# A gated two-layer transformer block with routed experts: row loads of expert tiles moved from GpSimd's gathers to SyncE's plain transfers

**Profile.** How to read it: one execution, slowest core, us unless ns; L and a number is a source line. 1 busy time by engine, 2 the same in 40 slices (tenths; PEclk the granted TensorE clock), 3 DMA queues, 4 the chain that set the end, 5 groups by cost and what they waited for, 6 DMA issues and landing times.

```text
span 4290.3 us, 116724 instructions
## 1 busy us (share of the span) xinstructions
PE 3535.7 (82%) x40304; PEld 2591.1 (60%) x40305; DVE 2908.6 (68%) x8203; ACT 2416.9 (56%) x4313; POOL 2571.4 (60%) x3001
## 2 busy tenths in 40 slices
PE   3888989989989988899888888888889758988820
PEld 2566666666666666666666666666666536766620
DVE  4577777777777777777777777777777656556643
ACT  3566666666666666666666666666666434544410
POOL 5466666666666666666666666666666564247756
PEclk9899999999999999999999999999999879999965
DMA  3433333333333333333333333333333134457755
GB/s 97 110 89 88 88 88 89 88 88 89 92 89 93 91 90 88 88 88 89 89 89 89 89 89 89 89 89 89 89 93 81 50 127 144 147 180 249 253 186 191
DMA packets 275358, 462.35 MB, mean 108 GB/s; under 512 B 38262, under 2 KB 130188, under 8 KB 274572
## 3 DMA queue, kind: packets, MB, share of 16 engines
q1 hardware_dynamic: 237196, 345.98, 28.7%
q0 software_dynamic: 37632, 109.10, 8.6%
HBM read 255.72 MB, written 180.36 MB: 102 GB/s over the span
## 4 chain that ended last, share of the span: by engine, by line
POOL 32%; issue 31%; PE 17%; DVE 9%; DMA 5%; ACT 4%; SPq 1%; POOLq 1%; ACTq 0%; DVEq 0%
POOL prob L681 16%; PE ps L1149 4%; PE ps L1163 3%; PE ps L910 3%; POOL key_stack L768 3%; POOL slot_rows L702 3%; DMA query_stack<-queries_laid_out 2%; POOL hid L694 2%; POOL key_rows L715 1%; POOL rstd L671 1%; PE ps L1136 1%; DMA queries_laid_out<-Q_l 1%; ACT xn L1231 1%; DVE negmax L1477 1%; PE ps L900 1%
## 5 line engine op out<-in xcount | busy, mean ns | idle before, releaser
L681 POOL TENSOR_TENSOR prob<-prob 128x512 f16<-128x512 f32 x1024 | 1208.8, 1189 | 170.8 <-ACT prob L1217 168.3
L1477 DVE TENSOR_REDUCE negmax<-ps 128x4 bf16<-128x512 f32 x1024 | 701.3, 685 | 618.8 <-PE ps L849 614.1
L1215 ACT ACTIVATE prob<-ps,lnP 128x512 f32<-128x512 f32 x1024 | 702.1, 686 | 232.4 <-PE ps L879 231.0
L1217 ACT ACTIVATE prob<-ps,lnP 128x512 f16<-128x512 f32 x1024 | 706.6, 690 | 0.0
L900 PE MATMUL ps<-V_h,prob 128*128 128x17 f16 x8192 | 468.5, 172 | 43.0 <-DVE mT L1482 32.0
L900 PEld LDWEIGHTS ps<-V_h,prob 128*128 128x128 f16 x8192 | 417.4, 97 | 112.8 <-issue 38.1
L849 PE MATMUL ps<-key_stack,query_stack 128*128 128x128 f16 x4096 | 410.8, 225 | 25.1 <-DMA query_stack<-queries_laid_out 13.0
L876 PE MATMUL ps<-mT,pick 128*128 128x128 bf16 x4096 | 412.4, 225 | 14.6 <-ACT prob L1217 13.8
L900 PE MATMUL ps<-V_l,prob 128*128 128x17 f16 x4096 | 408.9, 171 | 0.0
L879 PE MATMUL ps<-query_stack,key_stack 128*128 128x256 f16 x2048 | 407.1, 282 | 0.0
L689 POOL TENSOR_TENSOR x_after_c<-att,x_after_b 128x256 f32<-128x256 f32 x128 | 93.0, 726 | 486.5 <-DVE att L1465 486.5
(11 more groups left out here) (281 smaller groups left out, 9381.8 us busy)
## 6 DMA issues: line engine op xcount, KB each, us to landing
query_stack<-queries_laid_out SPq DMA_DIRECT2D x384, 128.0 KB, 4.1
key_stack<-keys_laid_out SPq DMA_DIRECT2D x192, 256.0 KB, 3.9
ydram<-x_ln SPq DMA_DIRECT2D x144, 256.0 KB
x_ln<-in_x SPq DMA_DIRECT2D x32, 512.0 KB, 3.7
ctx_in<-in_ctx SPq DMA_DIRECT2D x32, 512.0 KB, 3.6
queries_laid_out<-Q_h SPq DMA_DIRECT2D x64, 256.0 KB, 2.1
queries_laid_out<-Q_l SPq DMA_DIRECT2D x64, 256.0 KB, 2.4
x_in<-in_x SPq DMA_DIRECT2D x32, 512.0 KB, 5.4
```

Of the source, the lines that this page charges most:

```text
L681: pool.tensor_tensor(PL[:, v % 4, :], P32[:, v % 4, :], PH[:, v % 4, :], ALU.subtract)\
L1215: act.activation(P32[:, v % 4, :], src, ACT.Exp, bias=lnP[:, :], scale=scale)\
L1217: act.activation(PH[:, v % 4, :], src, ACT.Exp, bias=lnP[:, :], scale=scale)\
L1477: dve.tensor_reduce(negmax[:, k % 2, 4 * r:4 * r + 4], ps[:, SQ, :].rearrange("p (c k) -> p c k", c=4), AX, ALU.max, negate=True).then_inc ...
```

**Old kernel.**

- median of three runs: 4289.99 us
- lowest, highest: 4284.78, 4290.77 us
- the profiled execution's own time: 4292.15 us
- its span: 4290.3 us
- busy: TensorE, VectorE, ScalarE, GpSimd: 3535.7, 2908.6, 2416.9, 2571.4 us
- mean granted TensorE clock: 0.929

**Task.**

```python
x = x + tanh(g_xattn[0]) * attention_0(layernorm(x), ctx)          # 16 heads
x = x + tanh(g_ffn[0])   * top1_experts(layernorm(x))
x = x + tanh(g_xattn[1]) * attention_1(layernorm(x), ctx)
# the last part, xf = layernorm(x) as (16384, 256):
shared_out = silu(xf @ sw1) * (xf @ sw3) @ sw2
s = sigmoid(xf @ router_w.T)
_, topk_idx = top_k(s + router_bias, 2)                            # 2 of 8 experts
gates = s_sel / (s_sel.sum(axis=1) + 1e-09)
h = gelu(einsum('nd,edh->neh', xf, ew1)); y = einsum('neh,ehd->ned', h, ew2)
routed_out = einsum('ned,ne->nd', y, comb)                         # comb holds the gates
x = x + tanh(g_ffn[1]) * (shared_out + routed_out)
```

**Patch.** The row load of a tile becomes a plain transfer on SyncE. It reads the first row's number from the table into a register and uses it as the base. A tile's load waits for the transposes two tiles back, as before. The padding of the second half, spread over tiles 16 to 23 before, is issued by GpSimd as soon as its table is made; GpSimd then issues the result gathers without row loads between them. The additions, 8 in one place before after every fourth tile, are two after each tile, four tiles later; the stores of the sums and the loads of the bases move with them. The zeros of the spare tiles are written ahead of the expert weights' load, before the last turn's base store.

```diff
@@ -28,7 +28,6 @@
 TILE = 2 * P
 
 COMBINE_AT, COMBINE_EVERY = 4, 4
-PAD_AT = 16
 TABLE_TILES = 2 + E
 CAP = 64 * P + TILE
 
@@ -114,7 +113,6 @@
     half_tiles = 2 * (seqs // HALVES) * P // TILE + E
     tiles = HALVES * half_tiles
     assert seqs // HALVES * P <= CAP - TILE and half_tiles % 4 == 0 and 2 + TABLE_TILES <= half_tiles // 2
     base_rows = nc.dram_tensor("base", (groups, P, SEQS, D), F32, kind="Internal").ap()
     slot_rows = nc.dram_tensor("slot_rows", (HALVES * REGION, D), I32, kind="Internal").ap()
     qd = nc.dram_tensor("queries_laid_out", (2, 2, P, KT * TOK), F16, kind="Internal").ap()
@@ -546,6 +544,11 @@
                     sp.dma_start(base_rows[i - 1], x_out[:, :, :]).then_inc(base_stored.sem, 16)
 
             def load_experts():
+                for h in range(HALVES):
+                    spare = slot_rows[h * REGION + E * CAP:(h + 1) * REGION, :]
+                    sp.dma_start(spare.rearrange("(n p) d -> p n d", p=P),
+                                 zeros[:, :].bitcast(I32).unsqueeze(1).to_broadcast([P, 2 * E, D]))\
+                        .then_inc(spare_filled, 16)
                 sp.wait_ge(st_ready[1].sem, st_ready[1].at(groups - 1, UNITS - 1))
                 for t in range(KT):
                     sp.dma_start(experts_in[t], a["ew1"][t * P:(t + 1) * P, :]).then_inc(w_loaded[2], 16)
@@ -556,11 +559,6 @@
                         .then_inc(w_loaded[3], 16)
 
             turns(run_turn, sp.Fori, load_experts)
-            for h in range(HALVES):
-                spare = slot_rows[h * REGION + E * CAP:(h + 1) * REGION, :]
-                sp.dma_start(spare.rearrange("(n p) d -> p n d", p=P),
-                             zeros[:, :].bitcast(I32).unsqueeze(1).to_broadcast([P, 2 * E, D])).then_inc(spare_filled, 16)
-
             def store_tile(i):
                 sp.wait_ge(r_out.sem, r_out.at(i, 0))
                 sp.dma_start(yg[i // half_tiles][i % half_tiles], r_y[i % 2]).then_inc(r_stored[i % 2].sem, 16)
@@ -574,21 +572,45 @@
                 sp.wait_ge(combined.sem, combined.at(i, 0))
                 sp.dma_start(og[i], c_base[i % 2][:, :, :]).then_inc(o_stored[i % 2].sem, 16)
 
-            with sp.Fori(0, half_tiles // 4) as iq:
-                for par in range(4):
-                    sp.wait_ge(r_out.sem, r_out.at(iq * 4 + par, 0))
-                    sp.dma_start(yg[0][iq * 4 + par], r_y[par % 2]).then_inc(r_stored[par % 2].sem, 16)
+            def load_rows(i):
+
+                row = sp.value_load(ridx[0:1, i:i + 1], min_val=0, max_val=(HALVES * REGION - TILE) // 2)
+                sp.dma_start(r_in[i % 2].rearrange("p h d -> p (h d)").bitcast(I32), pair_rows[bass.ds(row, P), :])\
+                    .then_inc(r_loaded[i % 2].by(0), 16)
+
+            def load_ahead(i):
+                sp.wait_ge(r_turned.sem, r_turned.at(i, 0))
+                if i + 2 == half_tiles:
+                    sp.wait_ge(tables_made[1], 1)
+                    sp.wait_ge(padded[1], 16 * 2 * E)
+                if i + 2 < tiles:
+                    load_rows(i + 2)
+
+            sp.wait_ge(tables_made[0], 1)
+            sp.wait_ge(scattered.sem, scattered.before(groups))
+            sp.wait_ge(padded[0], 16 * 2 * E)
+            sp.wait_ge(spare_filled, 16 * HALVES)
+            load_rows(0)
+            load_rows(1)
+            load_ahead(0)
+            load_ahead(1)
+            for i in range(half_tiles):
+                load_ahead(i + 2)
+                store_tile(i)
 
             for i in range(half_tiles, tiles):
                 g, part = divmod(i - half_tiles - COMBINE_AT, COMBINE_EVERY)
-                if part == 0 and 0 <= g < half_groups:
-                    if g:
-                        store_out(g - 1)
+                if part == 0 and 2 <= g < half_groups + 2:
+                    store_out(g - 2)
+                if part == 1 and 0 <= g < half_groups:
                     if g == 0:
                         sp.wait_ge(base_stored.sem, base_stored.before(groups + 1))
                     load_base(g)
+                if i + 2 < tiles:
+                    load_ahead(i + 2)
                 store_tile(i)
-            store_out(half_groups - 1)
+            for g in range((half_tiles - 1 - COMBINE_AT) // COMBINE_EVERY - 1, half_groups):
+                store_out(g)
             for i in range(half_groups, groups):
                 load_base(i)
                 if i > half_groups:
@@ -754,13 +776,6 @@
 
             turns(run_turn, pool.Fori)
 
-            def load_rows(i):
-                if i >= 2:
-                    pool.wait_ge(r_turned.sem, r_turned.at(i - 2, 0))
-                pool.indirect_dma_start(r_in[i % 2].rearrange("p h d -> p (h d)").bitcast(I32), None, pair_rows,
-                                        bass.IndirectOffsetOnAxis(ridx[:, i:i + 1], 0))\
-                    .then_inc(r_loaded[i % 2].by(0), 16)
-
             def load_results(i, c):
                 if i >= 2 and c == 0:
                     pool.wait_ge(combined.sem, combined.at(i - 2, 0))
@@ -769,28 +784,15 @@
                                         bass.IndirectOffsetOnAxis(yidx[:, n:n + 1], 0))\
                     .then_inc(y_loaded[i % 2].by(c), 16)
 
-            pool.wait_ge(scattered.sem, scattered.before(groups))
-            pool.wait_ge(padded[0], 16 * 2 * E)
-            pool.wait_ge(spare_filled, 16 * HALVES)
-            for i in range(half_tiles):
-                load_rows(i)
-                if i == PAD_AT:
-                    pool.wait_ge(tables_made[1], 1)
-                if PAD_AT <= i < PAD_AT + E:
-                    pad(1, 2 * (i - PAD_AT))
-                    pad(1, 2 * (i - PAD_AT) + 1)
-            pool.wait_ge(padded[1], 16 * 2 * E)
-            per_tile = 2 * SEQS // COMBINE_EVERY
-            for i in range(half_tiles, tiles):
-                load_rows(i)
-                g, part = divmod(i - half_tiles - COMBINE_AT, COMBINE_EVERY)
-                if 0 <= g < half_groups:
-                    if g == 0 and part == 0:
-                        pool.wait_ge(tables_made[0], 2)
-                        for p_ in range(2):
-                            pool.wait_ge(r_stored[p_].sem, r_stored[p_].before(half_tiles // 2))
-                    for c in range(part * per_tile, (part + 1) * per_tile):
-                        load_results(g, c)
+            pool.wait_ge(tables_made[1], 1)
+            for n in range(2 * E):
+                pad(1, n)
+            pool.wait_ge(tables_made[0], 2)
+            for p_ in range(2):
+                pool.wait_ge(r_stored[p_].sem, r_stored[p_].before(half_tiles // 2))
+            for i in range(half_groups):
+                for c in range(2 * SEQS):
+                    load_results(i, c)
             pool.wait_ge(tables_made[1], 2)
             for p_ in range(2):
                 pool.wait_ge(r_stored[p_].sem, r_stored[p_].before(tiles // 2))
@@ -1802,20 +1804,24 @@
             rows_low(3, 1)
             hidden_low(2, 0)
             expert_out(1, 0, 1)
-            def combine(i, k):
+            def combine(i, part, parts):
+
                 par, ih = i % 2, i // 2
-                if k == 0:
-                    dve.wait_ge(b_loaded[par].sem, b_loaded[par].at(ih, "base"))
-                    dve.wait_ge(y_loaded[par].sem, y_loaded[par].at(ih, 2 * SEQS - 1))
-                else:
-                    dve.wait_ge(combined_first.sem, combined_first.at(i, 0))
-                for s in range(SEQS):
-                    c = k * SEQS + s
+                per = 2 * SEQS // parts
+                for c in range(part * per, (part + 1) * per):
+                    k, s = divmod(c, SEQS)
+                    if s == 0:
+                        if k == 0:
+                            dve.wait_ge(b_loaded[par].sem, b_loaded[par].at(ih, "base"))
+                            dve.wait_ge(y_loaded[par].sem, y_loaded[par].at(ih, 2 * SEQS - 1))
+                        else:
+                            dve.wait_ge(combined_first.sem, combined_first.at(i, 0))
                     n = i * 2 * SEQS + c
                     ins = dve.scalar_tensor_tensor(out=c_base[par][:, s, :], in0=c_y[par][:, c, :],
                                                    scalar=gate_of[:, n:n + 1], in1=c_base[par][:, s, :],
                                                    op0=ALU.mult, op1=ALU.add)
-                ins.then_inc((combined if k else combined_first).by(0), 1)
+                    if s == SEQS - 1:
+                        ins.then_inc((combined if k else combined_first).by(0), 1)
 
             def two_tiles(ih):
                 rows_low(ih * 2, 0)
@@ -1842,19 +1848,26 @@
             if 2 + TABLE_TILES < half_tiles // 2:
                 with dve.Fori(2 + TABLE_TILES, half_tiles // 2) as ih:
                     two_tiles(ih)
+            def combine_beside(t):
+
+                g, part = divmod(t - half_tiles - COMBINE_AT - COMBINE_EVERY, COMBINE_EVERY)
+                if 0 <= g < half_groups:
```

(20 more changed lines are left out.)

**After the run.** Faster: a run takes 0.78% less time than it did.

| | before | after |
|---|---|---|
| median | 4289.28 us (4 runs) | 4254.85 us (4 runs) |
| lowest, highest | 4284.78, 4290.77 us | 4252.61, 4259.36 us |
| span of the profiled execution | 4290.3 us | 4252.5 us |

The ratio is 0.9922, with a 95% interval of 0.9910 to 0.9933: 34 us less. The two profiled spans differ by 37.8 us.

What follows compares the result with a forecast made beforehand. The prediction took TensorE to set the first half's rate and GpSimd's gathers to hold up the second, after a handover bound by the zeros. Sum: 4290 - 14 - 2 - 29 = 4245 us, rounded to 4247, range 4222 to 4277.

Steps and rivals of the forecast that it cites:

- The handover from the turns to the tiles: Before the expert tiles: zeros' write of 14.12 us leaves the chain, rows at about 3531 instead of 3545 us, 14 us gone.
- The first half of the tiles: TensorE sets the rate at 3.54 us a tile; taking paddings out from between row gathers may give back 2 us.
- The second half: Last 72 tiles: with a third of GpSimd's load gone, an estimated 3.8 us a tile instead of 4.20, 29 us gained.
- The risk that was named: Row loads on SyncE take 7.7 us each to land: 4.6 us a tile, 29 us more, 4303 us; slower: 0.07.
- The tail: After the last tile: stays, GpSimd busy 60 of 90 us, second half's result gathers still starting after its last tile's store.

**Why the time fell, and where the prediction was right and wrong.**

The kernel became 34 us faster (4289.28 to 4254.85 us, ratio 0.9922, 0.9910 to 0.9933). The forecast was 4247 us in a range of 4222 to 4277 us. The main cause is not the plain transfer that names the change. Three waits went with it, each borne out by runs of its own: the write of zeros between the turns and the expert tiles (with it moved alone the kernel took 14 us less), GpSimd's wait for a table ahead of a row load (with the padding moved alone, 9 us less), and the burst of eight additions on VectorE (with the additions put back in one place, the changed kernel took 4265.4 us). Below, the first half is the first 72 of the 144 expert tiles, the second half the other 72, and their times are each from one profiled execution.

**The handover from the turns to the tiles: right, and 5 us too small.** The forecast took 14 us from the zeros' write of 14.12 us and expected rows at about 3531 us instead of 3545 us, where the second tile's rows had landed. TensorE's first transposes came at 3524.87 instead of 3543.95 us, 19 us earlier; moving the zeros' write alone gave 14 us, ratio 0.9967. The rest of the 19 us is at least partly variation between executions: among the kernels with early zeros the first transposes came between 3523.3 and 3528.7 us, among the others between 3541.1 and 3544.0 us.

**The first half of the tiles: too small, and another mechanism.** The forecast gave 2 us to the paddings and took them for a cost of issues. It was 8.3 us (272.9 to 264.7 us), and it goes back to one event: GpSimd, whose program has its issues in a fixed order, waited 9.4 us for the second half's table, with tile 17's row gather behind that wait. TensorE stood still for 5.8 us, and the granted clock of that 20 us stretch was 0.83, between its two levels of 1.2 and 2.4 GHz: 12 matmuls took 2.71 instead of 1.48 us. Padding from tile 32 instead of 16, with the sixteen issues kept, brought the first half to 264.5 us. The quiet stretch from 3700 to 3800 us could not show it; the one from 3600 to 3700 us had 711 matmuls instead of 790.

**The second half: this step failed, in size and in mechanism.** The forecast read from GpSimd's rows (busy 116, issue 28, waiting 16 of 160 us) that its three issues a tile set the pace, and that without the row gathers a tile would take 3.8 instead of 4.2 us, 29 us less. It was 10.5 us less (295.4 to 284.9 us). With the row gathers left on GpSimd and the additions dealt out, two after a tile, the second half took 280.1 us and the kernel 4275.42 us (ratio 0.9969); the stores of the sums, the loads of the bases and the result gathers moved with the additions there. With the rows loaded by SyncE, putting the additions alone back in one place raised the second half from 284.9 to 292.2 us, where kernels with nothing of this changed took 292.7 to 295.6 us. So a stop of VectorE once in four tiles held the tiles up before, more than GpSimd's issues: eight additions took 3.42 us, and the next tile's first product waits for VectorE. GpSimd was nearly full, but could not work ahead in that time, as it has only two row buffers to fill. The forecast counted VectorE's two additions a tile as a risk; they were the gain.

How much of the stop was additions and how much waiting stays open. The burst alone was worth 7.3 us with SyncE's row loads. In the kernel before, VectorE also waited for bases that had not landed, 5.8 us in six groups from 3820 to 4060 us, and 0.9 us with the additions dealt out and the base loads moved. No run separates these two. In the kernel whose row loads go first such waits were 6.2 us, and its second half was the shortest of those with all result gathers, so beside additions that are dealt out they cost little.

Nor was the reading of GpSimd idle. With the additions dealt out and the row gathers left on it, its gathers stood on the chain of waits 1.25 us apart, three in 3.75 us, and a tile took 3.89 us. It was the limit behind the first one.

**What the plain transfers brought: nothing where the change put them.** In the second half 284.9 us with them stand against 280.1 us without them, both with the additions dealt out; the result gathers stand in another place in the second kernel, and second halves without a reason to differ vary by 3 us. The whole times say the same: the three parts alone have ratios of 0.9967, 0.9979 and 0.9969, whose product is 0.9915, against 0.9922 for the whole change. A kernel with the three parts together and the gathers kept was not run. Issued ahead of SyncE's large transfers, the plain loads did bring something: the second half then took 273.5 us, below the 280.1 us with GpSimd's gathers.

**The risk that was named came true in part.** The forecast feared row loads behind 512 KB transfers on SyncE's queue. They landed in 4.2 to 6.5 us on the chain, and in 2.7 us (median) without the result gathers, when the second half took 260.2 us, 3.61 a tile, and its chain was nearly all TensorE's work. With SyncE issuing the row load ahead of the large transfers the second half took 273.5 us and the kernel 4240.41 us (ratio 0.9892). So of 24.7 us between the changed kernel and TensorE's own pace, the queue's order explains 11.4; the other 13.3 went only when the gathers went. The Trainium skill says (DMA: Bandwidth & Descriptors, section Queues, rings and completion order) that each DMA engine takes a queue's work in the order of issue and goes round between the queues that have some. By that rule a row load waits behind 512 KB of its own queue, and shares the engines with gathers of GpSimd's queue. The two runs agree with it: 11.4 us came from the order, and with the order mended and the gathers kept a row load still landed in 4.6 us (median) instead of 2.7.

**The tail: right.** It was to stay as it was, and is 178.1 us in both.

That the sum came out near was partly luck. The terms added up to 45 us (the forecast of 4247 us has 43), and 34 were measured, because the handover was 5 us and the first half 6 us too small, and the second half 18 us too large. The three measured terms add up to 37.9 us, as the two profiled spans differ by 37.8 us and the medians by 34.

**What to carry to other kernels.**

An engine that is nearly full is not thereby the limit: look at what it waits for in between, and at what happens once per period (here eight additions in a row, 3.42 us every fourth tile), since with two row buffers GpSimd could not work ahead through such a stop. Once the stop is gone, the nearly full engine can be the next limit, as GpSimd was here at 3.75 us a tile. In an engine that works in order, a wait placed ahead of a load that others need can cost far more than the issues beside it (here 8.4 us against nothing that shows); read every stretch for one long wait, not the quiet stretch for its mean. When a short load on which the next tile hangs moves to another queue, issue it ahead of the large transfers of that queue: that alone was worth 11 us of the second half here, and without it the move brought nothing that was measured.

**What the runs showed of the hardware.**

A row load of 256 KB from SyncE landed in 2.7 us (median) beside stores and loads of its own queue, and in 4.6 us (median, load issued first) with GpSimd's gathers beside it. In the tail, where nothing held it up, one gather followed the next at GpSimd every 1.25 us (80 in 100 us in the changed kernel), 0.95 us busy and 0.30 us issue, whatever was changed ahead of it; the tail stayed within 177.3 and 178.5 us in all eight kernels. A load whose base a register holds cost SyncE about 0.35 us for the issue. Reading the number ahead of it took 0.27 us (median, 0.26 to 0.88 us, in the changed kernel from 3820 to 4060 us), and 0.15 us of register work followed.
